# Full attention: value products placed by a list of score steps, and both parts of the negated maxima made on VectorE

## What was changed

Two things, both in the program of the attention heads. (1) Value product p of a head was issued after exponential steps 8, 11, 14, 17, 20 and 23 (p = 0 to 5), and after steps 1 and 2 of the next turn (p = 6 and 7). It is now issued after steps 8, 11, 13, 16, 18, 21 and 23 (p = 0 to 6), and after step 2 (p = 7). (2) The high part of the negated maxima was made by ScalarE, between two exponentials; VectorE now makes it, ahead of the first reduction of the next head. The low part and the transpose stay on VectorE, behind that reduction.

```diff
+        WEIGHED_AFTER = (8, 11, 13, 16, 18, 21, 23)
...
             @block.scalar
-                def max_high(n, u):
-                    if n == 0:
-                        act.wait_ge(cleared, 3)
-                    act.wait_ge(top_ready, n + 1)
-                    wait_reuse(act, m2T_ready, n, 1)
-                    nc.scalar.activation(m2[:, :, 0], mtop[:, u, :], ACT.Identity, scale=-1.0).then_inc(m2_high, 1)
...
-                pipeline(NU, 2, [(L_LATE, exps(NX - LATE, NX - LATE + 1)), (L_PLACE, max_high),
-                                 (L_LATE, exps(NX - LATE + 1, NX)), (L_EXP, exps(0, 3)), (L_OUT, numerators),
+                pipeline(NU, 2, [(L_LATE, exps(NX - LATE, NX)), (L_EXP, exps(0, 3)), (L_OUT, numerators),
                                  (L_EXP, exps(3, NX - LATE))])(act)
...
             @block.vector
+                def max_high(n, u):
+                    if n == 0:
+                        dve.wait_ge(cleared, 3)
+                    dve.wait_ge(top_ready, n + 1)
+                    wait_reuse(dve, m2T_ready, n, 1)
+                    nc.vector.tensor_scalar(m2[:, :, 0], mtop[:, u, :], -1.0, None, ALU.mult).then_inc(m2_high, 1)
...
-                pipeline(NU, 2, [(L_MAX, maxima(0, 1)), (L_PLACE, max_low), (L_PLACE, turn_max), (L_MAX, maxima(1, 7)),
+                pipeline(NU, 2, [(L_PLACE, max_high), (L_MAX, maxima(0, 1)), (L_PLACE, max_low), (L_PLACE, turn_max),
+                                 (L_MAX, maxima(1, 7)),
                                  (L_OUT, finish_sum), (L_MAX, maxima(7, 9)), (L_OUT, finish_inverse),
                                  (L_MAX, maxima(9, PAIRS)), (L_MAX, top)])(dve)
...
                     order += [(lag, for_exp(i)), (L_MAX, for_max(j))]
-                    if i >= 8 and i % 3 == 2:
-                        order.append((lag, weigh((i - 8) // 3)))
-                    if i in (1, 2):
-                        order.append((L_OUT, weigh(WT // 2 - 3 + i)))
+                    if i in WEIGHED_AFTER:
+                        order.append((lag, weigh(WEIGHED_AFTER.index(i))))
+                    if i == 2:
+                        order.append((L_OUT, weigh(WT // 2 - 1)))
                     if i == 4:
                         order.append((L_OUT, turn_out))
```

## The computation

```python
def _L1_attn_ref(x, Wq, Wk, Wv, Wo, bo):
    H, D = (NUM_HEADS, HEAD_DIM)          # 16, 16
    q = (x @ Wq.T).reshape(B, T, H, D).transpose(0, 2, 1, 3)
    ...
    s = jnp.einsum('bhtd,bhsd->bhts', q, k) / scale
    m = jnp.max(s, axis=-1, keepdims=True)
    e = jnp.exp(s - m)
    num = jnp.einsum('bhts,bhsd->bhtd', e, v)
    den = jnp.sum(e, axis=-1, keepdims=True) + EPS
    out = (num / den).transpose(0, 2, 1, 3).reshape(B, T, H * D)
    return out @ Wo.T + bo
```

## Where the time went without the edit

| | |
|---|---|
| measured, three runs | 1813.24, 1818.96 and 1912.09 us, median 1818.96 us |
| profiled execution, slowest core (core 0) | span 1814.5 us; the cores 1803.3 to 1814.5 us |
| busy over the whole span | TensorE 82%, VectorE 70%, ScalarE 55%, GpSimd 26% |
| attention heads | first maximum product at 1171.4 us, last transposed sum at 1472.0 us |
| a stretch of 17 us in it (1313 to 1330 us) | TensorE busy 15.97, VectorE 14.95, ScalarE 13.18, GpSimd 0.92 us; granted clock 1.00 |
| 1193 to 1211 us (first head with exponentials) | granted clock 0.50 |

### Its profile

The page is one execution under the profiler, slowest core; times in us unless marked ns, Lnnn a source line. Parts: engine busy times, 40 slices in busy tenths (PEclk is TensorE's granted clock), DMA queues, the critical chain, the costliest instruction groups (busy, mean ns, idle before and its releaser), DMA issues. The chain is left out here.

```text
span 1814.5 us, 34723 instructions; the slowest of 8 cores (1803.3 to 1814.5 us)
## 1 busy us (share of the span) xinstructions
PE 1494.2 (82%) x12526; PEld 1115.8 (61%) x12526; DVE 1269.1 (70%) x3191; ACT 1003.7 (55%) x2447; POOL 479.1 (26%) x649
## 2 busy tenths in 40 slices
PE   4698885769999799699997986799999966876767
PEld 2366774347787699577876885444444434765657
DVE  3774997569998565599885665388888815853854
ACT  3312430658878554488885442247777743852663
POOL 1262852054453000454540002100000014402310
PEclk9798896889999899899998997869999987988898
DMA  4000100021000100210001002412222102011000
GB/s 106 24 24 18 33 5 1 1 61 35 21 13 6 34 19 1 61 30 25 13 6 29 25 24 82 149 49 72 61 62 71 40 1 82 4 52 61 20 8 15
DMA packets 42858, 65.38 MB, mean 36 GB/s; under 512 B 8426, under 2 KB 26496, under 8 KB 41024
## 3 DMA queue, kind: packets, MB, share of 16 engines
q1 hardware_dynamic: 41472, 62.04, 11.8%
q0 software_dynamic: 288, 0.79, 0.2%
q10 hardware_dynamic: 928, 0.34, 0.1%
HBM read 51.78 MB, written 8.52 MB: 33 GB/s over the span
## 5 line engine op out<-in xcount | busy, mean ns | idle before, releaser
L2243 DVE TENSOR_REDUCE ah_mpart<-ah_ps_m 128x1 f32<-128x1024 f32 x192 | 228.2, 1217 | 54.0 <-PE ah_ps_m L2283 53.9
L2204 ACT ACTIVATE ah_pm<-ah_ps_s 128x512 f32<-128x512 f32 x384 | 204.6, 597 | 60.4 <-PE ah_ps_s L2301 56.0
L1329 POOL TENSOR_TENSOR wa_turned<-wa_by_cos,wa_by_sin 128x1024 f32<-128x1024 f32 x43 | 102.2, 2377 | 281.7 <-DVE wa_by_sin L1444 281.7
L2283 PE MATMUL ah_ps_m<-ah_k_st,ah_q_st 48*128 48x512 f32 x384 | 154.6, 482 | 26.0 <-DVE ah_mpart L2243 14.8
L1380 ACT ACTIVATE wa_pr<-wa_pr,wa_nmx 128x256 f32<-128x256 f32 x336 | 167.0, 509 | 7.8 <-DVE wa_nmx L1492 6.2
L2301 PEld LDWEIGHTS ah_ps_s<-ah_q_st,ah_k_st 50*128 50x128 f32 x512 | 82.7, 191 | 95.4 <-ACT ah_pm L2204 77.0
L2301 PE MATMUL ah_ps_s<-ah_q_st,ah_k_st 50*128 50x512 f32 (+1 forms) x512 | 137.6, 380 | 3.3 <-DMA ah_q_st<-ah_m2T 1.1
L1321 POOL TENSOR_TENSOR wa_rn<-wa_ssm,consts 128x16 f32<-128x16 f32 x43 | 126.7, 2946 | 3.6
L1398 ACT ACTIVATE wa_pT<-wa_ps_p 128x512 f32<-128x512 f32 x168 | 92.2, 597 | 61.0 <-PE wa_ps_p L1600 61.0
L1486 DVE CUSTOM_DVE_ANT_0 wa_pr<-wa_ps_s,wa_mask 128x256 f32<-128x256 f32 x336 | 121.8, 419 | 4.1 <-PE wa_ps_s L1651 3.8
L1600 PE MATMUL wa_ps_p<-identity,wa_pr 128*128 128x128 f32 x672 | 102.8, 288 | 23.0 <-ACT wa_pr L1389 17.4
(11 more groups left out here) (294 smaller groups left out, 4427.1 us busy)
## 6 DMA issues: line engine op xcount, KB each, us to landing
lw_stage<-in_l_w_dram SPq DMA_DIRECT2D x36, 256.0 KB, 3.5
ah_k_st<-k_parts SPq DMA_DIRECT2D x32, 256.0 KB
lw_stage<-in_l_wqkv_dram SPq DMA_DIRECT2D x24, 256.0 KB, 3.1
wa_table_in<-in_l_table_all_dram SPq DMA_DIRECT2D x32, 128.0 KB
k_parts<-ai_parts SPq DMA_DIRECT2D x16, 256.0 KB
ah_k_st<-k_parts SPq DMA_DIRECT2D x32, 128.0 KB
ah_q_st<-q_parts SPq DMA_DIRECT2D x32, 96.0 KB
late<-inner SPq DMA_DIRECT2D x42, 63.5 KB
```

What stands on the lines that cost most here:

```text
L1329: nc.gpsimd.tensor_tensor(turned[:, :, :], by_cos[:, :, :], by_sin[:, :, :], ALU.add).then_inc(sum_done, 1)
L2204: nc.scalar.activation(pm[:, i % RING * COLS:(i % RING + 1) * COLS], ps_s[i % 3][:, :], ACT.Exp, scale=DF ** -0.5).then_inc(p_ready, 1)
L2243: nc.vector.reduce_max(mpart[:, u, i // 2, i % 2:i % 2 + 1], ps_m[i % 2][:, :, :].rearrange("p a k -> p (a k)"), AX_X).then_inc(max_done, 1)
L2283: mm = nc.tensor.matmul(ps_m[i // 2 % 2][:, i % 2, :], q_st[MAX_ROWS, u, t * P:(t + 1) * P].bitcast(F32R), k_st[MAX_ROWS, u, ch * COLS:(ch ...
```

## Measured

Run time stayed within half a per cent, up by 0.48%.

Against the kernel before, the changed kernel took 1.0048 times as long (95% interval 1.0024 to 1.0071); the median of all runs went from 1820.66 to 1827.74 us. Half a per cent slower lies outside what chance explains and far inside 2%. The ratios here compare only executions in which neither die ran visibly slower at a lower clock. Run again beside the experiments it took 1.0017 times as long (0.9986 to 1.0048). Both intervals hold 1.0024 to 1.0048, some 4 to 9 us.

The account below looks back on a forecast made before the run. The prediction took VectorE to bound the attention heads; about 0.15 us a head won against 0.15 to 0.25 added, taken as -1 us from 1813 to 1819 us, gave 1815 us, 8 in 10 between 1801 and 1826.

Parts of the forecast that it names:

- The added operation: Attention heads: ScalarE's small operation (212 ns there) moves to VectorE, the bounding engine, adding 0.15 to 0.25 us a head.
- VectorE sets the pace: Attention heads: a 17.21 us head is VectorE's own work plus 1.94 us waiting for maximum products; ScalarE has time to spare.
- mere crowding of value products: After steps 23, 1 and 2, value products cost VectorE waits of 0.84 + 0.24 + 0.23 us, which go.
- the halved pairs: Value products inside maximum-product pairs: j = 6 and 20 cost about 0.6 us each, the next halved pair about 0.3 us.
- 1.8 us of waits instead of 1.94: VectorE's waits in a head after the new value product positions, against before; about 0.15 us a head won.
- The prediction's way to a slower end: Back-to-back halved pairs cost 0.63 us each (2.5 us a head); added operation 0.75 us over 15 heads; near 1827 us.
- The sum itself: Waits won and operation added, over some 14 steady heads: between -2 and +2 us, taken as -1 us.
- The base: Starting level for the whole kernel's forecast: the fast runs' 1813 to 1819 us, from which 1 us was taken.

## Afterwards

### Why the prediction was wrong

The prediction held the time for unchanged: 1815 us, at most 1826. Measured were 1827.74 us and 1.0048 times the time before (1.0024 to 1.0071), and 1.0017 times (0.9986 to 1.0048) when the kernel ran again. The main cause in the changed stage is a chain that runs from head to head. Each head's maxima go through the high and low part, a transpose and four small DMAs before the head's first exponential step can start. The change lengthened this chain by 0.40 to 0.49 us. The added operation makes up 0.2 of it, and the DMAs land 0.18 to 0.26 us later because they are issued right behind large loads. The new positions of the value products win only 0.33 us in the rest of the head, so a head is 0.07 to 0.17 us longer. The second cause is that on some cores TensorE's clock falls to 1.2 GHz inside the last head.

A head runs from one top reduction (which ends its maxima) to the next. Medians over twelve heads of each of eight cores, in us; the last column is the time of the average core in the executions compared, less that of the kernel before on the same chip, with a 95% interval:

| | top reduction to transpose | transpose to last landing | top reduction to first exponential step | from there to the next top reduction | head | average core |
|---|---|---|---|---|---|---|
| before | 1.42 | 4.08 | 5.59 | 11.63 | 17.22 | |
| changed, two traces | 1.61, 1.61 | 4.26, 4.34 | 5.99, 6.08 | 11.30, 11.29 | 17.29, 17.39 | +3.1 (0.6 to 5.6), run again |
| high part on VectorE alone | 1.62 | 4.08 | 5.79 | 11.64 | 17.42 | +2.5 (0.5 to 4.5) |
| new positions alone | 1.42 | 4.61 | 6.12 | 11.29 | 17.44 | +2.1 (0.0 to 4.2) |
| changed, the four DMAs ahead of the loads | 1.61 | 4.08 | 5.82 | 11.32 | 17.13 | +0.9 (-1.0 to 2.8) |

- **"VectorE sets the pace, so its waits and its work are the sum."** This step failed. In the trace of before, the first exponential step of a head always starts 0.09 us after the last of the four DMAs has landed. The prediction took the wait of 0.84 us behind this step for mere crowding of value products and left the landing out. With no value product inside a pair of maximum products, the waits of 0.70 and 0.64 us at the halved pairs went. But the one behind this step grew to 1.22 us, and a head still took 16.84 to 17.07 us, where 15.7 to 16.3 had been estimated for a pace set by VectorE's work and TensorE's lateness.
- **"1.8 us of waits instead of 1.94, so 0.15 us a head is won."** Not with the landing in the way: VectorE waited 1.95 us in a head of the changed kernel. With the four DMAs ahead of the loads it waited 1.78 us, what the prediction had summed.
- **Loads ahead of the four DMAs.** This was not in the prediction at all. Once the last maximum product of a head is done, SyncE issues some 0.5 MB of loads for a later head. In the new order that product comes closer to the top reduction, so the loads are issued 2.88 us ahead of the transpose instead of 3.34. The four DMAs are issued as promptly as before, 0.4 us behind the start of the transpose, and land later: 4.26 to 4.34 us behind it instead of 4.08. With SyncE issuing them ahead of these loads and nothing else changed, they landed after 4.08 us again. A head fell from 17.25 to 17.43 us, uneven, to 17.13 us on every core, and the sixteen heads (from the first to the last copy of a transposed sum on a core) took 252.0 to 252.2 us without a fall of the clock, where the kernel before takes 253.4. That isolates this part: 0.1 to 0.3 us a head. It also explains why the new positions alone gave 17.33 to 17.55 us a head instead of a gain: there the loads are 2.68 us ahead and the landing takes 4.61 us. The added operation moves the transpose 0.2 us away from the loads and so gives back in the landing what it costs: without it the chain takes 6.12 us, with it 5.99 to 6.08. The Trainium skill ("DMA: Bandwidth & Descriptors", the section "Queues, rings and completion order") says that a DMA engine takes its descriptors in ring order and that the increment of a DMA's semaphore lands only after every earlier write of that engine. The landing times agree, 4.08 us with the loads far ahead or behind and 5.40 us with them 1.88 us ahead.
- **The added operation, 0.15 to 0.25 us a head.** Right where it stands alone. The distance from the top reduction to the next reduction grew from 0.09 to 0.28 us. With this part of the change alone a head took 17.40 to 17.44 us against 17.20 to 17.24, and the kernel 1.0004 times as long (0.9974 to 1.0033).
- **The halved pairs, 0.6 us for the first and 0.3 for the next.** Right in size: 0.70 and 0.64 us for the first, 0.23 us for the next, and 0.38 us where the late landing comes on top. The prediction's way to a slower end, 0.63 us at each of them and near 1827 us, came close to the measured time by luck: the four waits were 1.95 us in all, not 2.5.
- **The sum itself.** Minus 0.15 and plus 0.15 to 0.25 us a head give 0 to +1.4 us over 14 heads. The prediction widened this to -2 to +2 and took -1, on the other side of nought.
- **The clock in the last head.** Not thought of. When no maximum products are left, exponential steps 3 to 8 of the last head run without a value product. Before, two value products stood ahead of them, behind steps 1 and 2; now only one does. In the two traces of the changed kernel five of sixteen cores fell from 2.4 to 1.2 GHz, all during the value product behind step 8, and took about 263 us instead of 255 for the sixteen heads. With the new positions in the last two heads only, two of eight fell there (261.6 us against 254). Over all traces it was 11 of 48 cores with the new positions, and none of 32 where two value products stand among the first three steps of the last head (two of these fell earlier, at step 0, behind some 0.9 us of idle time). "TensorE: Matmul & The Clock Gate" (the Trainium skill, Part 1) says that the clock is set by how busy the array has been recently, and that the window it watches runs freely, so that the same kernel differs from run to run. That only some cores fell agrees with it. What in the new order makes the clock fall stays open.
- **The base.** 1815 us was taken from three runs of before, whose median over 20 runs is 1820.66. Of the 12.7 us between forecast and measurement, 5.7 are this base.

What the causes add up to: over the sixteen cores traced, the sixteen heads take 257.5 us on average (255.6 and 259.4 for the two traces) against 253.9, so 3.6 us more. Five falls of 8 us are 2.5 us of this; the rest is the longer head. That agrees with the 3.1 us that the average core lost when the kernel ran again, and its slowest core lost no more than that. By both intervals the kernel takes some 4 to 9 us more as a whole, and where the part above 3 to 4 us comes from is not shown. Restoring the old positions in the last two heads, which takes the falls behind step 8 away, still measured 1.0046 (1.0022 to 1.007), and taking the loads out of the way measured 1.0011 (0.9987 to 1.0035) with two falls left. The traces show both causes; the times alone are too coarse to divide the total between them.

### What to carry to other kernels

Before summing the waits of the busiest engine, follow the value that crosses from one turn of a pipeline to the next, DMAs included. If its consumer starts a constant time after the landing (here 0.09 us), that loop sets the turn as well, and waits taken away elsewhere come back at this place. When the order of work moves, look at what the earlier finish of one buffer lets a DMA queue issue ahead of a small transfer that is urgent; here swapping two entries of the queue's order turned a head that had become 0.1 to 0.2 us longer into one 0.1 us shorter than before. And read a stage over all cores: the slowest core of the page had its whole difference outside the changed stage.

### What the runs showed of the hardware

Four DMAs of 1.5 KB take 2.62 us to issue, and the last lands 4.01 to 4.06 us after the transpose starts even in the last head, where no loads are left; behind some 0.5 MB of loads it was up to 6.3 us (with the transpose ahead of the first reduction). A fall of the clock behind step 8 of the last head lasts to its end, some 20 us. In the changed kernel's second trace the stretch 1460 to 1478 us ran wholly at 0.50 on a core that fell and at 1.00 on one that did not, although TensorE counts as busier there (17.39 us against 13.77). In three of the ten traces two cores of one die also show a granted clock of 0.81 for some 70 to 80 us in the first heads; with the high part alone moved, on core 4, heads took 18.2 us in it and 17.4 us after it (columns as above):

```profile
1213.00:1294.00 81.00, 80.84 (x549) 36.12 (x546) 69.03 (x86) 58.79 (x112) 3.72 (x12) 0.81 0.24 62
1300.00:1380.00 80.00, 74.50 (x566) 33.67 (x561) 70.49 (x90) 60.33 (x116) 4.37 (x14) 1.00 0.23 62
```

This came and went in kernels with the old and with the new positions, and it is why a head was read by its median on a core.
